# A gated two-layer block: the order of the steps between attention and experts, and the engine that copies six weighted sums out of PSUM

## The chip, the cores and the metric

One core of one Trainium2 chip runs the whole program. The metric is the device time of one execution in microseconds (us), as the median of several. Engines are called by their names in the trace: PE (TensorE), DVE (VectorE), ACT (ScalarE), POOL (GpSimd) and SP, whose queue issues nearly all transfers.

## The reference

Eight batches of 128 tokens and 256 features pass through four residual steps. In numbers: B = 8, 16 heads of 8 in the second attention, 8 experts of width 176 with two chosen per token, and a shared expert of width 704.

```python
x = x + tanh(g_xattn[0]) * long_convolution_mixer(layernorm(x), k, bias, ctx, ctx)
x = x + tanh(g_ffn[0])   * quantised_mlp(layernorm(x), kernel, bias)
x = x + tanh(g_xattn[1]) * attention(layernorm(x), ctx, mask, mask, Wq, bq, Wk, bk, Wv, bv)
x = x + tanh(g_ffn[1])   * experts(layernorm(x), ...)
# attention, per batch and head: queries and keys are the 256 feature columns
dot  = (q.T @ k) / sqrt(8), masked;  out = v @ softmax(dot).T * mask
# experts: softmax router, the two largest of eight renormalised
out = sum_e combine[e] * ((silu(x @ w_gate[e]) * (x @ w_up[e])) @ w_down[e])
out = out + sigmoid(x @ shared_gate_w) * ((silu(x @ sw_gate) * (x @ sw_up)) @ sw_down)
```

## The kernel before, in words

Every engine has a program written out by hand; the order of its instructions is the order of the code, and engines meet only by semaphores. The change touches the second half: the attention of the third step, and the way into the experts.

**Attention.** The work is cut into 16 octets (`o`), two to a batch; an octet is eight heads. For an octet PE computes the products that DVE reduces to row maxima (`max_pair`, two octets ahead, four per octet, L1224; DVE `maximum`, L927), folds the maxima into the queries (`add_max`, L1246), computes eight scores (`score`, L1263), and weighs the values with the exponentials (`weigh`, L1278, half an octet at a time). ACT takes the exponentials from the scores (`exp_head`, L440) and the turned queries (`take_q2`, L446). Scores and turned queries share PSUM banks 4, 5 and 7 in turn, so a score waits until the exponential of the use three before has read its bank. The weighed sums of a batch collect in bank 6. For batches 0 to 5 `take_ov` (L934, on DVE) copies them to `OV`, a part of tile `T`; SP then writes them to DRAM (`regroup`), reads the softmax sums back, DVE takes reciprocals (`reciprocal_of`), SP sends those through DRAM too (`give_back`), and POOL adds the batch to `X` (`add_attention`, L642 to L644). SP's queue is in order: `regroup(b)`, with its wait for the write, stands ahead of `give_back(b - 1)`. Batches 6 and 7 go without DRAM: ACT copies them in two parts (`take_parts`, L454), DVE finishes them (`finish`, L941 to L943; `invert`, L949).

**The passage to the experts.** Each batch needs its statistics (`sums_of`, `variance` on DVE), a power for the inverse deviation (`power`, POOL, L534), and a normalisation into `XN` (`normalise`, L668). PE turns `XN` (`turn_x`, L1334; the first four batches inside octet 14 as `turn_early`), DVE copies it to `XT` (`take_x`, L980) and splits it into a high and a low part `XTH`, `XTL`, PE computes router logits (`logits`, L1345), DVE ranks them (`route`, `expert_weights`, L987 to L1010), and PE turns the resulting weights (`turn_weights`, L1351), which DVE splits (`split_weights`). Tokens go in two groups: t = 0 is batches 0 to 3, t = 1 is batches 4 to 7.

**Experts.** Hidden units go in 17 chunks of 128. Each chunk and group needs `products` (twelve matmuls, L1374 to L1376), `factors` (one, L1382), DVE's `multiply_gates` and `low_hidden`, ACT's `act_silu` and `act_hi`, and `down` (twelve matmuls, L1391 to L1393) into banks 0 to 3, which `clear` (L1356) zeroes first. Chunk weights land in `WST` and are split into `WHI` and `WLO`: the first three chunks wholly by POOL (`split_ahead`), the fourth's high part by ACT and its low part by POOL (`split_low(3, 3)`).

Of the kernel before, what the change touches and what calls it, by code (L numbers as in the profile page):

```python
# [26 lines left out]
def flamingo_program(nc, x, ctx, ctxT, mask, maskT, kpad, skip, gains, kern, biasq, wqkvT, bqk, bv,  # L27
# [5 lines left out]
    with stack:  # L33
# [306 lines left out]
        def _(act):  # L340
# [101 lines left out]
            def take_q2(o):  # L442
# [3 lines left out]
                act.activation(Q2[:, o % 2, :, :].rearrange("p a l -> p (a l)"), PS[:, turn_bank(use_of_max(o)), :], ACT.Copy).then_inc(S["q2_done"], 1)  # L446

            def take_parts(b):

                act.wait_ge(S["pv_done"], 4 * b + 4)  # L450
                need(act, "od_out", 32 * BD)
                need(act, "swap_done", b - BD)
                for e in range(2):
                    act.activation(OV[0][:, e * L:(e + 1) * L], PS[:, 6, e * L:(e + 1) * L], ACT.Copy, scale=side[:, 1 - e:2 - e]).then_inc(S["parts_done"], 1)  # L454
# [3 lines left out]
            for o in range(NO):  # L458
                for i in range(3):
                    exp_head(o, i)  # L460
                if o == NO - 2:
                    take_parts(B - 2)
                exp_head(o, 3)
                exp_head(o, 4)
                if o + 1 < NO:
                    take_q2(o + 1)
                exp_head(o, 5)
                exp_head(o, 6)
                exp_head(o, 7)
# [37 lines left out]
            def act_chunks(i, first=False, last=False):  # L507
                for m in range(8):
# [4 lines left out]
                    elif m == 6 or (m == 7 and not last):  # L513
                        split_w(i + 1, m - 6)
                    if first and m == 3:
                        router_exp(1)
                    act_silu(i, m)
                    if first and m in (1, 2):
                        turned_high(m + 1, slice(4, 7) if m == 1 else slice(7, 8))
                    act_hi(i, m)  # L520

# [9 lines left out]
        def _(pool):  # L531
# [138 lines left out]
            for o in range(NO - 2):  # L670
# [16 lines left out]
                if o == 12:  # L687
                    power(8, slice(2, 4))
                    normalise(8, range(2, 4))
                if o == 13:  # L690
                    split_ahead(2)
            add_attention(B - 3)
            add_attention(B - 2)
            power(9, slice(4, 7))
            pool.wait_ge(S["pv_done"], 2 * NO - 2)
            normalise(9, range(4, 7))
            split_low(3, 3)
            add_attention(B - 1)
            power(10, slice(7, 8))
# [11 lines left out]
        def _(dve):  # L711
# [217 lines left out]

            def take_ov(b):  # L930

                dve.wait_ge(S["pv_done"], 4 * b + 4)
                need(dve, "od_out", 32 * (b - 1))
                dve.tensor_copy(OV[b % 2], PS[:, 6, :]).then_inc(S["ov_done"], 1)  # L934

            def finish(b):
# [28 lines left out]
            for o in range(NO - 2):  # L965
                for p in range(4):
                    maximum(o + 2, p)
                    if o % 2 == 0 and o > 0 and p == 0:
                        take_ov(o // 2 - 1)
                    if o % 2 == 0 and o > 3 and p == 3:  # L970
                        reciprocal_of(o // 2 - 2)
                if o % 2 == 0 and o > 4:
                    sums_of((o - 6) // 2)
                if o in (8, 12):
                    variance(range(o // 2 - 4, o // 2 - 2))

# [62 lines left out]

            reciprocal_of(BD - 1)  # L1040
            finish(B - 2)
            invert(B - 2)
# [4 lines left out]
            after(dve, dve.tensor_copy(token_group(XTH, 0), token_group(XT, 0)), "xth_done", 1)  # L1047
            dve.tensor_tensor(token_group(XTL, 0), token_group(XT, 0), token_group(XTH, 0).bitcast(f32), ALU.subtract).then_inc(S["xtl_done"], 1)
            sums_of(5)
            sums_of(6)  # L1050
            variance(range(4, 7))
            dve.wait_ge(S["router_in"], 32)
            route(0)
            expert_weights(0)
            finish(B - 1)
# [3 lines left out]
            invert(B - 1)  # L1059
            low_hidden(0, 0)  # L1060
            take_x(2, slice(4, 7), banks(2, 2)[:, 0:768])
            multiply_gates(0, 1)
            sums_of(7)
            variance(range(7, 8))
            low_hidden(0, 1)
            take_x(3, slice(7, 8), PS[:, 3, 256:512])
            gate_hidden(0, 2)
            route(1)
            expert_weights(1)
            gate_hidden(0, 3)  # L1070
            split_weights(1)
# [13 lines left out]
        def _(pe):  # L1085
# [328 lines left out]
            clear(0)  # L1414
            pe.wait_ge(S["ov_done"], B)
            products(0, 1, 0)
            pe.wait_ge(S["cbt_done"], 2)
            factors(0, 0, 0)
            turn_x([(k, b, place(3 * k + b - 4)) for k in range(2) for b in range(4, 7)])
            factors(0, 1, 0)  # L1420
            down(0, 0, 0)
            gate_up(0, 2, 0)
            turn_x([(k, 7, place(6 + k)) for k in range(2)])
            down(0, 1, 0)
            logits(1)
            gate_up(0, 3, 0)
            down(0, 2, 0)
            turn_weights(1)
            pe.wait_ge(S["xtl_done"], 3)
            products(0, 4, 1)  # L1430
            down(0, 3, 0)
            pe.wait_ge(S["cbt_done"], 4)
# [96 lines left out]
```

## Time and profile before

| | |
|---|---|
| median of 3 runs | 388.95 us (388.81 to 391.35) |
| the profiled execution | 391.5 us, span 389.7 us |
| PE, busy share of the span | 359.5 us, 92% |
| DVE | 280.5 us, 72% |
| ACT | 171.1 us, 44% |
| POOL | 145.5 us, 37% |
| mean granted clock of PE | 0.966 of full |

The span runs from the first to the last instruction of the profiled execution; the time is what the device reports for the same execution. All starts further down count from the start of the span. The octets lie between about 130 and 224 us, the experts behind them. A busy share is an average over stages with different limits, so the waits inside a stage say more than these figures.

### The profile page before, as it was taken

The numbers are of one execution on the slowest core, as the hardware profiler recorded it, in microseconds if no ns is written. First come the engines' busy times: TensorE is split into PE (matmuls) and PEld (weight loads), VectorE is DVE, ScalarE is ACT, GpSimd is POOL, SyncE is SP. The second block draws the span as 40 slices with busy tenths as digits, with TensorE's granted clock in tenths as the row PEclk, the third lists the DMA queues.
The fourth block names the chain that finished last, engine by engine and source line by source line (L and its number), as shares of the span: only waits on it lengthen the run. The fifth ranks groups of instructions, "written<-read, shape, count | busy, mean of one in ns | idle before, by whom it ended". The sixth has DMA issues, their size and how long they took to land.

```text
span 389.7 us, 6580 instructions
## 1 busy us (share of the span) xinstructions
PE 359.5 (92%) x2410; PEld 248.4 (64%) x2414; DVE 280.5 (72%) x435; ACT 171.1 (44%) x308; POOL 145.5 (37%) x165
## 2 busy tenths in 40 slices
PE   6999999858579999999999977999999999999993
PEld 4644445624123666666765555888888888888863
DVE  4999998998876999999996686764454445444445
ACT  3500003654123598888887433534324522443320
POOL 1685896650222001266554964204201410330100
PEclk9899999978989999999998889999999999999998
DMA  7816223370046101111132210003300310120003
GB/s 272 267 40 189 48 74 94 128 286 0 1 164 217 41 8 37 46 58 58 45 103 82 62 41 6 2 0 98 95 2 12 126 50 0 50 93 0 2 0 108
DMA packets 21099, 29.27 MB, mean 75 GB/s; under 512 B 4424, under 2 KB 14160, under 8 KB 20944
## 3 DMA queue, kind: packets, MB, share of 16 engines
q1 hardware_dynamic: 20064, 28.37, 22.9%
q10 hardware_dynamic: 1008, 0.54, 0.5%
q8 instruction: 17, 0.28, 0.3%
q14 instruction: 10, 0.08, 0.1%
HBM read 19.76 MB, written 2.85 MB: 58 GB/s over the span
## 4 chain that ended last, share of the span: by engine, by line
PE 65%; DVE 18%; DMA 7%; POOL 4%; issue 3%; SPq 1%; ACT 1%; DVEq 0%; POOLq 0%
PE PS L1374 7%; PE PS L1375 7%; PE PS L1376 7%; PE PS L1278 5%; PE PS L1263 4%; PE PS L1393 4%; PE PS L1392 4%; PE PS L1391 4%; PE PS L1224 4%; PE PS L1174 3%; PE PS L1123 2%; PE PS L1124 2%; PE PS L1127 2%; DMA VA<-ctxT_in 2%; DVE negm L927 2%
## 5 line engine op out<-in xcount | busy, mean ns | idle before, releaser
L927 DVE TENSOR_REDUCE negm<-PS 128x4 f32<-128x1024 f32 x64 | 75.2, 1217 | 6.7 <-PE PS L1224 6.7
L651 POOL TENSOR_TENSOR KS<-C,QS 128x768 fp32r<-128x768 f32 x17 | 31.3, 1843 | 100.6 <-ACT QS L492 100.4
L505 ACT ACTIVATE QS<-osb 128x512 fp32r<-128x512 f32 x33 | 20.8, 631 | 79.0 <-DVE osb L1031 79.0
L1028 DVE TENSOR_TENSOR KVP<-KVP,PS 128x512 f32<-128x512 f32 x33 | 22.7, 688 | 44.8 <-PE PS L1376 42.2
L1374 PE MATMUL PS<-HI,QS 128*128 128x512 f32 x128 | 51.3, 401 | 0.5 <-DVE FX L943 0.5
L1375 PE MATMUL PS<-LO,QS 128*128 128x512 f32 x128 | 50.7, 396 | 0.0
L1376 PE MATMUL PS<-HI,KS 128*128 128x512 f32 x128 | 50.3, 393 | 0.0
L1391 PE MATMUL PS<-QS 128*128 128x256 f32 x128 | 36.3, 284 | 2.3 <-DVE KS L1038 2.3
L1038 DVE TENSOR_TENSOR KS<-osb,QS 128x512 fp32r<-128x512 f32 x33 | 22.8, 691 | 21.6 <-ACT QS L505 21.6
L440 ACT ACTIVATE KVP<-PS 128x512 f32<-128x512 f32 x64 | 34.1, 599 | 8.5 <-PE PS L1263 7.5
L1174 PE MATMUL PS<-kq,identb 128*128 128x512 bf16 x114 | 31.2, 417 | 5.6 <-DVE small L741 4.2
L1392 PE MATMUL PS<-KS,QS 128*128 128x256 f32 x128 | 36.2, 283 | 0.0
L1393 PE MATMUL PS<-QS,KS 128*128 128x256 f32 x128 | 36.2, 283 | 0.0
L1224 PE MATMUL PS<-KS,QS 32*128 32x256 f32 x256 | 34.9, 305 | 1.1 <-DVE negm L927 1.1
L1263 PE MATMUL PS<-Q,KS 32*128 32x256 f32 x256 | 34.8, 329 | 0.9 <-ACT KVP L440 0.7
L557 POOL TENSOR_TENSOR KVP<-VT,VA 128x1024 f32<-128x1024 f32 x15 | 31.1, 2077 | 8.4 <-PE PS L1127 8.3
L1263 PEld LDWEIGHTS PS<-Q,KS 32*128 32x128 f32 x256 | 22.8, 188 | 16.2 <-issue 7.3
L1224 PEld LDWEIGHTS PS<-KS,QS 32*128 32x128 f32 x256 | 25.2, 183 | 5.1 <-DVE negm L927 3.3
L1374 PEld LDWEIGHTS PS<-HI,QS 128*128 128x128 f32 x128 | 24.5, 192 | 5.6 <-DVE FX L943 0.9
L1376 PEld LDWEIGHTS PS<-HI,KS 128*128 128x128 f32 x128 | 24.4, 190 | 5.4
L1391 PEld LDWEIGHTS PS<-QS 128*128 128x128 f32 x128 | 24.4, 191 | 4.5 <-issue 3.4
L1375 PEld LDWEIGHTS PS<-LO,QS 128*128 128x128 f32 x128 | 24.6, 192 | 4.0
(213 smaller groups left out, 704.6 us busy)
## 6 DMA issues: line engine op xcount, KB each, us to landing
C<-wpack_in SPq DMA_DIRECT2D x16, 448.0 KB, 3.2
KS<-KVP SPq DMA_DIRECT2D x12, 256.0 KB, 2.7
T<-kpad_in SPq DMA_DIRECT2D x16, 128.0 KB, 3.1
QS<-HI SPq DMA_DIRECT2D x8, 256.0 KB, 2.7
od_dram<-T SPq DMA_DIRECT2D x12, 128.0 KB
X<-x_in SPq DMA_DIRECT2D x2, 512.0 KB, 5.2
VA<-ctxT_in SPq DMA_DIRECT2D x1, 1024.0 KB, 8.4
C<-ctx_in SPq DMA_DIRECT2D x1, 1024.0 KB, 7.0
```

What stands on the lines that cost most here:

```text
L440: act.activation(PR[o % 2][i], PS[:, turn_bank(use_of_score(o, i)), :], ACT.Exp).then_inc(S["p_done"], 1)
L651: pool.tensor_tensor(WLO[r], WST[r % 2][:, 0:768], WHI[r][:, 0:768].bitcast(f32), ALU.subtract).then_inc(S["wlo_done"], 1)
L927: dve.tensor_reduce(negm[:, o % 2, p // 2, g:g + 2, :], banks(g, 2).rearrange("p (g h s) -> p g h s", g=2, h=2), AX.X, ALU.max, negate=Tru ...
L1174: mm(PS[:, bank, :], identb[:, :], kq[:, :, :].rearrange("p k f -> p (k f)"), start=True, stop=True)
L1224: last = mm(PS[:, g, half * L:(half + 1) * L], QS[j][rows, a, b2, half * 128:(half + 1) * 128], KS[j][rows, a, b2, :], start=True, stop=True)
L1263: last = mm(PS[:, bank, k * L:(k + 1) * L], KS[j][rows, a0 + a, b2, k * 128:(k + 1) * 128], Q2[rows, o % 2, a, :], start=True, stop=True)
L1374: mm(o, WHI[r][:, c], xh[:, k, :, :], start=(k == 0), stop=False)
L1375: mm(o, WHI[r][:, c], xl[:, k, :, :], start=False, stop=False)
L1376: last = mm(o, WLO[r][:, c], xh[:, k, :, :], start=False, stop=(k == 1))
L1391: mm(o, HHI[m % 2][:, c], WHI[r][:, 512:768], start=False, stop=False, skip_group_check=True)
L1392: mm(o, HHI[m % 2][:, c], WLO[r][:, 512:768], start=False, stop=False, skip_group_check=True)
L1393: last = mm(o, HLO[m % 2][:, c], WHI[r][:, 512:768], start=False, stop=False, skip_group_check=True)
```

## The change

ACT takes the six `take_ov` copies from DVE, each after the third exponential of an even octet. The rest re-sorts the passage. DVE does the statistics of batch 3, the variance of batches 2 and 3 and, in POOL's place, their normalisation after its last maximum; the first route comes ahead of the statistics of batches 5 and 6; PE delays its wait for the last sums and its turns of batches 4 to 7, and draws products ahead of factors and down products; POOL splits the third chunk's weights one octet earlier, and the fourth chunk's low part after adding batch 7; ACT takes the gates ahead of the copies of turned rows and of the second router exponential.

```diff
--- before.py
+++ after.py
@@ -445,6 +445,12 @@
                 need(act, "e_ps", 8 * (o - 1))
                 act.activation(Q2[:, o % 2, :, :].rearrange("p a l -> p (a l)"), PS[:, turn_bank(use_of_max(o)), :], ACT.Copy).then_inc(S["q2_done"], 1)
 
+            def take_ov(b):
+
+                act.wait_ge(S["pv_done"], 4 * b + 4)
+                need(act, "od_out", 32 * (b - 1))
+                act.activation(OV[b % 2], PS[:, 6, :], ACT.Copy).then_inc(S["ov_done"], 1)
+
             def take_parts(b):
 
                 act.wait_ge(S["pv_done"], 4 * b + 4)
@@ -460,6 +466,8 @@
                     exp_head(o, i)
                 if o == NO - 2:
                     take_parts(B - 2)
+                elif o % 2 == 0 and o > 0:
+                    take_ov(o // 2 - 1)
                 exp_head(o, 3)
                 exp_head(o, 4)
                 if o + 1 < NO:
@@ -512,12 +520,16 @@
                         split_w(i, m + 2)
                     elif m == 6 or (m == 7 and not last):
                         split_w(i + 1, m - 6)
+                    if not (first and m == 3):
+                        act_silu(i, m)
+                    if first and m == 2:
+                        turned_high(2, slice(4, 7))
+                    act_hi(i, m)
+                    if first and m == 2:
+                        act_silu(i, 3)
+                        turned_high(3, slice(7, 8))
                     if first and m == 3:
                         router_exp(1)
-                    act_silu(i, m)
-                    if first and m in (1, 2):
-                        turned_high(m + 1, slice(4, 7) if m == 1 else slice(7, 8))
-                    act_hi(i, m)
 
             act_chunks(0, first=True)
             with act.Fori(1, NCH // 4 - 1) as i:
@@ -685,17 +697,15 @@
                     split_ahead(1)
                     clear(CBT[1])
                 if o == 12:
-                    power(8, slice(2, 4))
-                    normalise(8, range(2, 4))
-                if o == 13:
                     split_ahead(2)
+            power(8, slice(2, 4))
             add_attention(B - 3)
             add_attention(B - 2)
             power(9, slice(4, 7))
             pool.wait_ge(S["pv_done"], 2 * NO - 2)
             normalise(9, range(4, 7))
+            add_attention(B - 1)
             split_low(3, 3)
-            add_attention(B - 1)
             power(10, slice(7, 8))
             normalise(10, range(7, 8))
             for n, b in enumerate((slice(4, 7), slice(7, 8))):
@@ -927,12 +937,6 @@
                 dve.tensor_reduce(negm[:, o % 2, p // 2, g:g + 2, :], banks(g, 2).rearrange("p (g h s) -> p g h s", g=2, h=2),
                                   AX.X, ALU.max, negate=True).then_inc(S["s_used"], 1)
 
-            def take_ov(b):
-
-                dve.wait_ge(S["pv_done"], 4 * b + 4)
-                need(dve, "od_out", 32 * (b - 1))
-                dve.tensor_copy(OV[b % 2], PS[:, 6, :]).then_inc(S["ov_done"], 1)
-
             def finish(b):
 
                 sums, inv = FX[b % 2][:, 0:L], OV[1][:, 0:L]
@@ -965,14 +969,12 @@
             for o in range(NO - 2):
                 for p in range(4):
                     maximum(o + 2, p)
-                    if o % 2 == 0 and o > 0 and p == 0:
-                        take_ov(o // 2 - 1)
                     if o % 2 == 0 and o > 3 and p == 3:
                         reciprocal_of(o // 2 - 2)
-                if o % 2 == 0 and o > 4:
+                if o in (6, 8, 10):
                     sums_of((o - 6) // 2)
-                if o in (8, 12):
-                    variance(range(o // 2 - 4, o // 2 - 2))
+                if o == 8:
+                    variance(range(2))
 
             def take_x(n, b, src):
 
@@ -1038,6 +1040,11 @@
                 dve.tensor_tensor(HLO[m % 2], HH[m % 2], HHI[m % 2].bitcast(f32), ALU.subtract).then_inc(S["hlo_done"], 1)
 
             reciprocal_of(BD - 1)
+            sums_of(3)
+            variance(range(2, 4))
+            dve.wait_ge(S["rstd_done"], 8)
+            for b in range(2, 4):
+                dve.tensor_scalar(XN[:, b, :], X[:, b, :], mv[:, b, 0:1], rstd[:, b:b + 1], ALU.subtract, ALU.mult).then_inc(S["xn_done"], 1)
             finish(B - 2)
             invert(B - 2)
             sums_of(4)
@@ -1046,28 +1053,29 @@
             take_x(1, slice(0, 4), banks(2, 2))
             after(dve, dve.tensor_copy(token_group(XTH, 0), token_group(XT, 0)), "xth_done", 1)
             dve.tensor_tensor(token_group(XTL, 0), token_group(XT, 0), token_group(XTH, 0).bitcast(f32), ALU.subtract).then_inc(S["xtl_done"], 1)
+            dve.wait_ge(S["router_in"], 32)
+            route(0)
+            expert_weights(0)
             sums_of(5)
             sums_of(6)
             variance(range(4, 7))
-            dve.wait_ge(S["router_in"], 32)
-            route(0)
-            expert_weights(0)
             finish(B - 1)
             dve.wait_ge(S["cbt_zero"], 3)
             split_weights(0)
             multiply_gates(0, 0)
             invert(B - 1)
             low_hidden(0, 0)
+            multiply_gates(0, 1)
+            low_hidden(0, 1)
             take_x(2, slice(4, 7), banks(2, 2)[:, 0:768])
-            multiply_gates(0, 1)
             sums_of(7)
             variance(range(7, 8))
-            low_hidden(0, 1)
+            gate_hidden(0, 2)
             take_x(3, slice(7, 8), PS[:, 3, 256:512])
-            gate_hidden(0, 2)
+            multiply_gates(0, 3)
             route(1)
+            low_hidden(0, 3)
             expert_weights(1)
-            gate_hidden(0, 3)
             split_weights(1)
             for m in range(4, 8):
                 gate_hidden(0, m)
@@ -1412,22 +1420,24 @@
             products(0, 0, 0)
             turn_weights(0)
             clear(0)
-            pe.wait_ge(S["ov_done"], B)
             products(0, 1, 0)
             pe.wait_ge(S["cbt_done"], 2)
+            pe.wait_ge(S["ov_done"], B)
             factors(0, 0, 0)
+            factors(0, 1, 0)
+            products(0, 2, 0)
             turn_x([(k, b, place(3 * k + b - 4)) for k in range(2) for b in range(4, 7)])
-            factors(0, 1, 0)
             down(0, 0, 0)
-            gate_up(0, 2, 0)
+            factors(0, 2, 0)
+            products(0, 3, 0)
             turn_x([(k, 7, place(6 + k)) for k in range(2)])
             down(0, 1, 0)
             logits(1)
-            gate_up(0, 3, 0)
+            factors(0, 3, 0)
             down(0, 2, 0)
-            turn_weights(1)
             pe.wait_ge(S["xtl_done"], 3)
             products(0, 4, 1)
+            turn_weights(1)
             down(0, 3, 0)
             pe.wait_ge(S["cbt_done"], 4)
             clear(1)
```

The order lists below print instructions in program order; `[waits ...]` are semaphores, `x3` repetitions. Line numbers of the changed kernel are some ten higher than those of before.

ACT in an even octet, before: eight exponentials (`osb`, `CG`, `XN` take them) and the turned queries.

```order
L440 ACTIVATE osb<-PS 128x512 [waits pv_done,e_ps]
L440 ACTIVATE osb<-PS 128x512 [waits e_ps] x3
L440 ACTIVATE CG<-PS 128x512 [waits pv_done,e_ps]
L446 ACTIVATE Q2<-PS 128x512 [waits e_ps,aux_ps]
L440 ACTIVATE CG<-PS 128x512 [waits e_ps] x2
```

Now the copy of the batch before (`T<-PS`) stands among them:

```order
L440 ACTIVATE osb<-PS 128x512 [waits pv_done,e_ps]
L440 ACTIVATE osb<-PS 128x512 [waits e_ps] x2
L452 ACTIVATE T<-PS 128x512 [waits pv_done]
L440 ACTIVATE osb<-PS 128x512 [waits e_ps]
L440 ACTIVATE CG<-PS 128x512 [waits pv_done,e_ps]
L446 ACTIVATE Q2<-PS 128x512 [waits e_ps,aux_ps]
```

The copy moved between the third and fourth exponential, with a wait on the weighing (`pv_done`).

POOL from octet 12 on, before: power and normalisation of batches 2 and 3, then the maxima's negation (`NM`), the addition of batch 4 (`CT`, then `X<-X,CT`), and the split of the third chunk (`QS2`, `KS2`).

```order
L534 TENSOR_TENSOR rstd<-ve,mhalf 128x2 [waits var_done]
L668 TENSOR_SCALAR XN<-X,mv,rstd 128x256 [waits rstd_done]
L668 TENSOR_SCALAR XN<-X,mv,rstd 128x256
L628 CAST NM<-negm 128x2x4x2 [waits aux_ps,s_used]
L629 TENSOR_TENSOR NM<-negm,NM 128x2x4x2 [waits nm_done]
L642 TENSOR_TENSOR CT<-CT 128x256 [waits rd_in0,vn_in0]
L643 TENSOR_TENSOR CT<-CT,MB 128x256 [waits x3_done]
L644 TENSOR_TENSOR X<-X,CT 128x256 [waits x3_done]
L657 CAST QS2<-C 128x896 [waits w_in0,e_ps]
L651 TENSOR_TENSOR KS2<-C,QS2 128x768 [waits whi_done]
L642 TENSOR_TENSOR OT<-OT 128x256 [waits rd_in1,vn_in1]
L643 TENSOR_TENSOR OT<-OT,MB 128x256 [waits x3_done]
```

Now:

```order
L669 CAST QS2<-C 128x896 [waits w_in0,e_ps]
L663 TENSOR_TENSOR KS2<-C,QS2 128x768 [waits whi_done]
L640 CAST NM<-negm 128x2x4x2 [waits aux_ps,s_used]
L641 TENSOR_TENSOR NM<-negm,NM 128x2x4x2 [waits nm_done]
L654 TENSOR_TENSOR CT<-CT 128x256 [waits rd_in0,vn_in0]
L655 TENSOR_TENSOR CT<-CT,MB 128x256 [waits x3_done]
L656 TENSOR_TENSOR X<-X,CT 128x256 [waits x3_done]
L546 TENSOR_TENSOR rstd<-ve,mhalf 128x2 [waits var_done]
L654 TENSOR_TENSOR OT<-OT 128x256 [waits rd_in1,vn_in1]
```

The split moved ahead of the addition of batch 4, the power behind it, and the normalisations are gone from POOL.

DVE at the end of octet 13, before: the last four maxima, the last reciprocals, and the finish of batch 6.

```order
L927 TENSOR_REDUCE negm<-PS 128x4 [waits nm_done,s_ps]
L927 TENSOR_REDUCE negm<-PS 128x4 [waits s_ps] x3
L955 RECIPROCAL rc<-dc 128x32 [waits rd_out,dc_in1]
L941 STREAM_SHUFFLE T<-T 128x512 [waits parts_done]
L942 SCALAR_TENSOR_TENSOR T<-PS,side,T 128x256 [waits swap_done]
L943 SCALAR_TENSOR_TENSOR FX0<-PS,side,T 128x256
```

Now:

```order
L937 TENSOR_REDUCE negm<-PS 128x4 [waits nm_done,s_ps]
L937 TENSOR_REDUCE negm<-PS 128x4 [waits s_ps] x3
L959 RECIPROCAL rc<-dc 128x32 [waits rd_out,dc_in1]
L727 BN_STATS bst<-X 128x6 [waits x3_done]
L732 BN_AGGR mv<-bst 128x2 [waits dstep]
L732 BN_AGGR mv<-bst 128x2
L735 TENSOR_SCALAR ve<-mv 128x2 [waits dstep]
L1047 TENSOR_SCALAR XN<-X,mv,rstd 128x256 [waits rstd_done]
L1047 TENSOR_SCALAR XN<-X,mv,rstd 128x256
L945 STREAM_SHUFFLE T<-T 128x512 [waits parts_done]
```

Statistics, variance and two normalisations, with a wait for POOL's power (`rstd_done`), stand ahead of the finish of batch 6 (`STREAM_SHUFFLE`).

## Rows read from the trace of the kernel before

**Rows 1.** Busy time by engine over octets: us, PE, PEld, DVE, ACT, POOL, clock, DMA share.

```profile
143.60:149.09 5.49, 5.49 (x70) 3.67 (x70) 4.93 (x5) 4.70 (x10) 0.91 (x4) 1.00 0.17 51
149.09:154.49 5.40, 5.40 (x71) 3.68 (x70) 5.09 (x5) 4.71 (x10) 0.45 (x2) 1.00 0.11 27
...
181.71:187.58 5.87, 5.58 (x71) 3.68 (x70) 5.63 (x6) 4.82 (x10) 3.16 (x5) 1.00 0.16 42
```

**Rows 2.** Timeline, octet 4: start, us, engine, line, operation, count. ACT, then DVE.

```profile
153.11 1.08 ACT L440 ACTIVATE osb<-PS 128x512 f32<-128x512 f32 x2
...
154.29 0.60 ACT L440 ACTIVATE osb<-PS 128x512 f32<-128x512 f32 x1
154.78 0.59 ACT L440 ACTIVATE CG<-PS 128x512 f32<-128x512 f32 x1
155.35 0.60 ACT L446 ACTIVATE Q<-PS 128x512 fp32r<-128x512 f32 x1
...
154.03 0.68 DVE L934 COPY T<-PS 128x512 f32<-128x512 f32 x1
```

**Rows 3.** The same stretch on TensorE: scores and weighing.

```profile
155.43 0.38 PE L1263 MATMUL PS<-Q,KS 32*128 32x256 f32 x2
...
156.56 0.42 PE L1278 MATMUL PS<-osb,CT 128*32 128x256 f32 x4
```

**Rows 4.** Chain of waits that ended last: start, us, what.

```profile
198.67 0.53 SPq L297
199.24 6.05 DMA od_dram<-T
...
209.97 2.47 DMA CT<-rd_dram
...
256.43 0.47 PE PS L1356 x2
```

**Rows 5.** Timeline of POOL around the passage.

```profile
203.46 0.73 POOL L534 TENSOR_TENSOR rstd<-ve,mhalf 128x2 f32<-128x2 f32 x1
...
212.57 0.73 POOL L642 TENSOR_TENSOR CT<-CT 128x256 f32<-128x256 f32 x1 [4.08 <-DMA CT<-rd_dram]
...
214.19 0.73 POOL L644 TENSOR_TENSOR X<-X,CT 128x256 f32<-128x256 f32 x1
...
215.88 1.83 POOL L651 TENSOR_TENSOR KS<-C,QS 128x768 fp32r<-128x768 f32 x1
...
237.81 0.98 POOL L642 TENSOR_TENSOR FX<-FX 128x256 f32<-128x256 f32 x1 [6.52 <-DVE FX L949]
```

**Rows 6.** Timeline of DVE: one early line, then the passage.

```profile
116.26 1.38 DVE L734 TENSOR_SCALAR XN<-X,mv,rstd 128x256 f32<-128x256 f32 x4 [1.12 <-POOL rstd L534]
...
211.39 0.72 DVE L941 STREAM_SHUFFLE T<-T 128x512 f32<-128x512 f32 x1
...
212.94 1.74 DVE L949 RECIPROCAL FX<-T 128x256 f32<-128x256 f32 x1
...
215.30 1.21 DVE L980 COPY VT<-PS 128x1024 f32<-128x1024 f32 x1
...
218.29 1.62 DVE L1048 TENSOR_TENSOR LO<-VT,HI 128x1024 fp32r<-128x1024 f32 x1
...
224.54 0.20 DVE L987 COPY LG<-PS 128x36 f32<-128x36 f32 x1
...
228.42 0.44 DVE L1010 TENSOR_TENSOR CB<-EX,small 128x32 f32<-128x32 f32 x1
```

**Rows 7.** TensorE at the first transposes of normalised rows.

```profile
212.32 0.66 PE L1334 MATMUL PS<-ident,XN 128*128 128x128 f32 x4
```

**Rows 8.** Busy time in stretches of the passage, columns as in the first group.

```profile
230.30:233.70 3.40, 3.22 (x8) 2.56 (x9) 2.07 (x4) 0.00 (x0) 0.98 (x1) 0.50 0.34 104
223.90:227.00 3.10, 3.10 (x18) 2.17 (x12) 2.86 (x12) 1.79 (x5) 2.12 (x2) 1.00 0.00 0
...
236.00:238.30 2.30, 0.09 (x1) 0.00 (x0) 2.30 (x3) 1.11 (x2) 0.49 (x1) 1.00 0.00 0
```

## The prediction, made before the changed kernel was run

> **What bounds the kernel now.** I read the chain of waits first, then the busy time of single octets, then the timelines of each engine where the chain leaves TensorE. The chain is TensorE's in nearly all of the attention and in the whole expert loop. An octet takes 5.40 us with TensorE busy throughout, or 5.49 where DVE also copies the sums [rows 1]. The exception is the passage between them. There the chain leaves TensorE at 198.67, when SP sends the sums of batch 5 off; that write takes 6.05 us, SP's queue holds batch 4's reciprocals back behind it, and POOL can add batch 4 only at 212.57, after 4.08 us of waiting [rows 4, 5]. From there the chain runs over POOL and DVE to the router's weights, and TensorE leads it again for good a little later. At 256.43 it clears the banks of the second token group [rows 4]; what follows is dense and the same in both kernels. So I count the change by two questions: what it does per batch in the attention, and when that clear comes.
>
> **The copies.** Taken from DVE: six copies of 0.68 [rows 2]. DVE is not the bound of an octet: the octet with the copy is only 0.09 longer [rows 1]. Given to ACT: six copies; ACT takes 0.59 to 0.60 for a 512-column read of PSUM, started every 0.48 when nothing is waited for (1.08 for two, less 0.60) [rows 2]. ACT works 4.70 of 5.49 us [rows 1], so it has room in sum, but not at this place. The copy stands after the third exponential (start 153.59), so it starts at 154.07, after the weighing it waits for; the fourth starts at 154.55 instead of 154.29, the fifth at 155.04 instead of 154.78 and ends at 155.63. Queued behind it is that fifth exponential, and TensorE's seventh score waits for its bank: it began at 155.43, 0.06 after the exponential's end at 155.37 [rows 2, 3], and now could at 155.69. Behind the score stand the fourth maximum's products, the last score and the weighing at 156.56 [rows 3]. The turned queries (155.35) slip by 0.17, and their user by less. Bounds per batch: minus 0.09 (TensorE absorbs all and DVE's share goes) and plus 0.26 (nothing absorbed). The products of the fourth maximum had waited on DVE anyway for a part of that time, so I take plus 0.12. Five batches lie ahead of the sixth copy, from which the chain leaves: **plus 0.6**, bounds minus 0.5 and plus 1.3. The sixth copy itself ends at the same time on either engine, within 0.1. In octet 9 TensorE lost 0.29 to DVE's statistics [rows 1]; that stays, since the copy before it was absorbed in waiting.
>
> **The tiles of batches 2 and 3.** POOL did their power and two normalisations inside octets 12 and 13; the power took 0.73 [rows 5]. Now DVE takes statistics and variance after the last maximum, POOL the power, DVE the two normalisations. POOL's power now stands behind its addition of batch 4, which comes at 212.57 and ends at 214.92 [rows 5]. So the power ends at about 215.7, and DVE, at 0.35 for a tile (1.38 for four) [rows 6], is done at 216.35. Queued behind this wait on DVE is the finish of batch 6, which began at 211.39 [rows 6]; on TensorE the transposes that read these tiles stand ahead of the last two scores of octet 14, and they began at 212.32 [rows 7]. TensorE then stands still for some 3.5 us, and ACT with it. This is the new wait, and the POOL cast and subtraction that moved ahead (the latter 1.83 at 215.88 [rows 5]) gain nothing there, as they only shorten what follows batch 4.
>
> DVE's chain from there: finish of batch 6 is 1.6 (211.39 to about 213.0), so 218.0; reciprocal 1.74, so 219.7; one statistic, 220.1; from the copy at 215.30 to the end of the low part at 219.91 are 4.6, so 224.7; route and weights from 224.54 to 228.86 are 4.3, so the weights are ready at 229.0 [rows 6]. They came at 228.86. The old chain got there over POOL's additions of batches 5 and 6, the new one over DVE, and the two are level: **plus 0.1**.
>
> **Behind the weights.** In this reading, DVE's statistics for batches 5 and 6 (0.9) stand behind the weights now, so batch 7's finish ends at 231.5 and the split of the turned weights at 232.9. TensorE runs the first products (about 2.8 at full clock, 12 matmuls, as in the 3.1 us stretch [rows 8]) from 227.4, turns the weights at 230.2, and goes on with the second products, which no longer wait for the finish, until 233.9. Next come: 0.7 of waiting for the first hidden product (DVE at 235.0), the third products until 237.8, six transposes and the first down product until 240.1, one factor. The fourth products wait 1.0: their low weights are now POOL's step after adding batch 7. That addition starts after DVE's reciprocal (236.7), takes 2.6 (0.98 and twice 0.74 with gaps [rows 5]), and the subtraction 1.83 brings 241.3. The products end at 244.1, the last transposes do not wait, then a down product, logits, a factor and a down product until 249.2, products of the fifth chunk until 252.0. The weights of the second group wait for their route, which now starts behind the hidden product of chunk 3 (248.7), so they are ready at 253.3: 1.4 of waiting. A down product later, at 255.4, comes the clear. It came at 256.43: **minus 1.0**, with the 0.1 above in it. What this gains is the 2.3 us gap at 236.0 and the stretch from 230.30 at half clock, whose 12 products cost 1.6 more than at full [rows 8]; what it pays back are the waits just listed.
>
> **The clock.** The granted clock was 0.50, the lower of the two levels, from 230.30 to 233.70, and 1.00 from 223.90 to 227.00; ahead of the low stretch TensorE had waited twice [rows 8]. The new wait of 3.5 us is longer than those. At the lower level the work from 216.1 on (transposes, three scores, two weighings) would take about twice as long, but the logits have 1.4 of slack against DVE; worked through, the clear comes between 0 and 1.45 later. I take **plus 1.0**. The Trainium skill (TensorE: Matmul & The Clock Gate, What's actually happening) has it that the low clock is the default and activity releases it; by that rule the upper end, plus 1.45, would hold, and a second low stretch later would be no surprise. The rows above agree on the order of waiting and falling.
>
> **The sum.** Profiled execution: span 389.7, time 391.5. Plus 0.6, minus 1.0, plus 1.0 is 392.1. That execution stands 2.55 over the median of 388.95. I take 1.6 of it to be the half-clock stretch, which the minus 1.0 already counts as gone; a run near the median has no such stretch to gain back. So from the median: 388.95 plus 0.6, minus 1.0, plus 1.6, plus 1.0 is 391.15, rounded **391.2**. If the median does hold that stretch, it is 389.55.
>
> **The rivals.** (1) *The clock stays low.* After TensorE's stop a second low stretch falls on the products behind 230, as in the profiled run: another 1.6. With the upper bound of the copies (0.7 more) and of the clock (0.45) this gives 393.9, over 1% slower; it decides from 1.6 us on and needs both. For it: three and a half idle us against the short ones that sufficed before. Against: products are the densest work there. (2) *No stop.* If batch 4's reciprocals land before TensorE comes to those transposes, the later times all come 3.35 earlier, with no lower clock: 391.2 less 3.35 less 1.0 is 386.9. For it: a write alone takes less than the 6.05 us seen beside a weight load. Against: SP's order is untouched, and a faster TensorE widens the gap. (3) *ACT has the room.* The score absorbs the shift (minus 0.5 in all instead of plus 0.6) and the clock stays full: 391.2 less 1.1 less 1.0 is 389.1. For it: ACT's 0.8 of idle time per octet. Against: the 0.06 between exponential and score. (4) The copies don't leave DVE's path, or the passage is bound elsewhere: then 389, as (3).
>
> **How the numbers follow.** The forecast has 0.45, (1) 0.15, (2) 0.12, (3) and (4) together 0.28. No measurement of this kernel tells less than about 1%, here 385.1 to 392.8, from no change. The forecast's own range is 389.6 to 392.8. The range for 8 in 10 leaves out the far ends of (1) and (2): 387.2 to 393.8. Slower by over 1%: 0.16, nearly all of it (1). Faster by over 1%: 0.04, if (2) holds and the waits behind the weights close as well. Within: 0.80.
>
> **What would show it.** In the profile after: ACT's copy after the third exponential of even octets, and TensorE's seventh score about 0.25 later against the weighing; octets of about 5.5; POOL's power of two tiles behind the addition at about 212.6 and DVE's normalisations waiting for it; TensorE idle until about 216 in octet 14 and the granted clock behind it; the fourth products waiting for POOL's subtraction; the second turn of the weights waiting for DVE; the clear at about 255.4 to 257. I am wrong if TensorE does not stop in octet 14, or if the octets with the copy take 5.40.

## The result: about 2% slower

The changed kernel took 397.87 us (median of 4 runs, 396.46 to 402.1), the kernel before 389.88 in the same job (4 runs, 388.81 to 391.35): a ratio of 1.022 with a 95% interval of 1.0132 to 1.0309: slower clear of the scatter, though whether by more than 2% is not settled. The prediction was 391.2, its range ended at 393.8; it is wrong by 4 us beyond the range. The profiled execution took 397.2, span 395.4. Some executions of a kernel run slow, at a lower granted clock (one of the kernel before took 399.15 where its median is 391.29): the medians below hold them, the ratios leave them out.

**The octets.** Busy time by engine over octets 4 and 5 of the changed kernel, then three stretches of its passage; columns as in [rows 1]. These answer to [rows 1, 8].

```profile
142.78:148.33 5.55, 5.55 (x71) 3.86 (x70) 4.81 (x4) 4.91 (x11) 0.91 (x4) 1.00 0.16 50
148.33:153.72 5.39, 5.39 (x71) 3.67 (x70) 4.71 (x4) 4.79 (x10) 0.44 (x2) 1.00 0.09 27
210.60:214.70 4.10, 0.14 (x2) 0.00 (x0) 0.43 (x2) 0.69 (x2) 2.85 (x4) 0.84 0.37 112
213.40:233.90 20.50, 18.48 (x110) 11.32 (x111) 12.83 (x33) 7.07 (x15) 6.61 (x10) 0.50 0.09 30
233.90:262.20 28.30, 25.20 (x146) 20.85 (x145) 20.85 (x40) 10.98 (x17) 12.46 (x11) 1.00 0.05 17
```

The first column after the colon is length, then PE, PEld, DVE, ACT, POOL. ACT has 11 instructions in the octet with the copy and DVE one less than in [rows 1]; the octet takes 5.55 where it took 5.49, one without a copy 5.39. The cost of a copy is visible and small. The third line is the stop: TensorE does 0.14 us of work in 4.1. The fourth is what the forecast did not have: from 213.40 to 233.90 the granted clock is 0.50, the lower of the two levels, though TensorE counts as busy for 18.48 of 20.50.

**The copy on ACT**, its timeline in octet 4; it answers to [rows 2].

```profile
153.37 0.62 ACT L452 ACTIVATE T<-PS 128x512 f32<-128x512 f32 x1
153.84 0.63 ACT L440 ACTIVATE osb<-PS 128x512 f32<-128x512 f32 x1
154.32 0.65 ACT L440 ACTIVATE CG<-PS 128x512 f32<-128x512 f32 x1
```

The copy (L452) and the exponentials behind it start 0.47 to 0.48 apart, as forecast. The fifth exponential ends at 154.97.

**The stop.** POOL around it, then DVE, then TensorE; answers to [rows 5 to 7]. In brackets stand the idle time before and what ended it.

```profile
211.23 0.72 POOL L654 TENSOR_TENSOR CT<-CT 128x256 f32<-128x256 f32 x1 [3.24 <-DMA CT<-rd_dram]
212.03 0.72 POOL L655 TENSOR_TENSOR CT<-CT,MB 128x256 f32<-128x256 f32 x1
212.83 0.72 POOL L656 TENSOR_TENSOR X<-X,CT 128x256 f32<-128x256 f32 x1
213.51 0.73 POOL L546 TENSOR_TENSOR rstd<-ve,mhalf 128x2 f32<-128x2 f32 x1
```

```profile
214.27 0.74 DVE L1047 TENSOR_SCALAR XN<-X,mv,rstd 128x256 f32<-128x256 f32 x2 [5.84 <-POOL rstd L546]
...
226.84 0.20 DVE L989 COPY LG<-PS 128x36 f32<-128x36 f32 x1 [4.71 <-PE PS L1353]
```

```profile
210.30 0.44 PE L1342 MATMUL PS<-ident,XN 128*128 128x128 f32 x2
214.74 0.80 PE L1342 MATMUL PS<-ident,XN 128*128 128x128 f32 x2 [4.00 <-DVE XN L1047]
...
217.96 1.94 PE L1286 MATMUL PS<-osb,OT 128*32 128x256 f32 x16
...
223.15 3.58 PE L1353 MATMUL PS<-rt,VT 128*128 128x9 f32 x16
```

Read downwards, this is one chain: the reciprocals of batch 4 land, POOL adds them (three instructions), only then raises the variances of batches 2 and 3 to their power, DVE normalises, TensorE transposes. Each release carries the name of the engine before it. Behind it 16 weighings take 1.94 us; in a run below (e4) with the clock at full level the same 16 take 1.07. The DVE line at 226.84 takes the first logits (L1353): DVE had waited 4.71 us for TensorE to finish them.

**The chain of waits**, start, us and what; it answers to [rows 4].

```profile
198.76 4.80 DMA od_dram<-T
...
208.66 2.44 DMA CT<-rd_dram
...
261.84 0.73 PE PS L1364 x2
```

The clear of the second group's banks (last line) came at 256.43 before, now at 261.84. That is 5.4 of the 5.7 us between the two profiled executions; from that clear to the end of the span it is 133.2 to 133.6 us in all kernels run here. Nearly all of the loss lies ahead of that line.

**The waits** of TensorE from 208 to 262: us in total, times, longest.

```profile
PE PS L1342 <- DVE XN L1047: 4.0, 1, 4.0
PE PS L1382 <- issue: 1.3, 1, 1.3
PE PS L1359 <- DVE CB L1012: 1.0, 1, 1.0
PE PS L1382 <- DVE osb L1033: 0.7, 1, 0.7
...
```

The last three are those forecast behind the router's weights: at 1.0 for POOL's low part (it shows as "issue"; e10 takes it away), 1.4 for the second weights and 0.7 for the first hidden product.

### The profile page after: what moved, and what is told of

The parts are those of the page before. It is cut to its first block, busy times and chain, and to the rows that moved or that the text cites. A ratio compares the mean times of both kernels' runs of the same rounds, so it can differ in the third digit from the quotient of the medians.

```text
span 395.4 us, 6581 instructions
## 1 busy us (share of the span) xinstructions
PE 363.6 (92%) x2410; PEld 252.0 (64%) x2414; DVE 278.8 (71%) x431; ACT 172.6 (44%) x314; POOL 141.8 (36%) x163
## 4 chain that ended last, share of the span: by engine, by line
PE 69%; DVE 19%; DMA 4%; issue 2%; ACT 2%; POOL 2%; SPq 1%; DVEq 0%; POOLq 0%
PE PS L1382 7%; PE PS L1383 7%; PE PS L1384 7%; PE PS L1286 7%; PE PS L1271 6%; PE PS L1401 4%; PE PS L1400 4%; PE PS L1399 4%; PE PS L1232 4%; PE PS L1131 2%; PE PS L1135 2%; PE PS L1132 2%; DVE bst L727 2%; PE PS L1182 2%; PE PS L1390 2%
## 5 line engine op out<-in xcount | busy, mean ns | idle before, releaser
L1040 DVE TENSOR_TENSOR KS<-osb,QS 128x512 fp32r<-128x512 f32 x33 | 24.5, 741 | 21.7 <-ACT QS L513 21.6
L1271 PE MATMUL PS<-Q,KS 32*128 32x256 f32 x256 | 38.6, 338 | 0.9 <-ACT KVP L440 0.7
L1271 PEld LDWEIGHTS PS<-Q,KS 32*128 32x128 f32 x256 | 24.6, 192 | 16.9 <-issue 7.6
L1182 PE MATMUL PS<-kq,identb 128*128 128x512 bf16 x114 | 29.9, 404 | 5.6 <-DVE small L751 4.2
L1232 PEld LDWEIGHTS PS<-KS,QS 32*128 32x128 f32 x256 | 26.1, 183 | 3.9 <-DVE negm L937 2.7
L1033 DVE TENSOR_TENSOR osb<-KVP,PS 128x512 f32<-128x512 f32 x33 | 22.7, 687 | 4.9 <-PE PS L1390 3.0
```

Of the source, the lines that this page charges most:

```text
L1182: mm(PS[:, bank, :], identb[:, :], kq[:, :, :].rearrange("p k f -> p (k f)"), start=True, stop=True)
L1232: last = mm(PS[:, g, half * L:(half + 1) * L], QS[j][rows, a, b2, half * 128:(half + 1) * 128], KS[j][rows, a, b2, :], start=True, stop=True)
L1271: last = mm(PS[:, bank, k * L:(k + 1) * L], KS[j][rows, a0 + a, b2, k * 128:(k + 1) * 128], Q2[rows, o % 2, a, :], start=True, stop=True)
```

## The experiments

Theory A: the stop comes from POOL's power standing behind the addition of batch 4, and the time is lost twice, in the stop and in the low clock behind it. Rival B: the clock is a bystander; the order behind the weights or ACT's copies cost the time. The runs were made in three jobs, in which the kernel before had medians of 391.93 (e1 to e4), 391.29 (e5 to e8) and 391.53 (e9 to e12). The changed kernel itself ran only in the job of the result, where the kernel before had 389.88, so a difference between it and a run below compares two jobs. Each verdict therefore rests on the ratio to the kernel before of the same job as well, and on where the clear comes in the profile.

**e1, the power first.** In POOL's program of the changed kernel:

```diff
+                if o == 13:
+                    power(8, slice(2, 4))
                 if o % 2 == 1 and o > 4:
                     add_attention((o - 5) // 2)
...
-            power(8, slice(2, 4))
```

> The changed kernel with one move: POOL's power for batches 2 and 3 stands ahead of its addition of batch 4 instead of behind it. Theory (the stop of TensorE in octet 14, 4.2 us from 210.6 to 214.7, and the granted clock of 0.50 that follows it from 213.4 to 233.9 are the loss): the stop goes, the clock is low for at most a few us, and the time falls by 7 to 10 us, to 387 to 391, at or under the kernel before. Rival A (the loss lies in the re-sorted steps behind the router's weights): the stop goes but the time falls by under 2 us, to 395 or more. Rival B (the clock falls because of the sparse work of octets 14 and 15, not because of the stop): the time falls by about the 4.2 us of the stop alone, to about 393, and the clock is still low for over 15 us.

389.6 us (10 runs), ratio 0.9971 [0.9931, 1.001]: 8.3 less than the changed kernel, 2.5% by the ratios. POOL's timeline, then the busy time of three stretches:

```profile
208.59 0.73 POOL L546 TENSOR_TENSOR rstd<-ve,mhalf 128x2 f32<-128x2 f32 x1 [0.52 <-DVE ve L736]
212.12 0.74 POOL L654 TENSOR_TENSOR CT<-CT 128x256 f32<-128x256 f32 x1 [2.81 <-DMA CT<-rd_dram]
```

```profile
208.00:213.00 5.00, 4.66 (x39) 3.36 (x39) 4.06 (x11) 4.45 (x10) 1.60 (x4) 1.00 0.37 111
216.70:226.90 10.20, 9.52 (x58) 6.40 (x58) 8.71 (x25) 4.27 (x10) 6.19 (x8) 0.50 0.10 37
247.50:250.90 3.40, 3.40 (x15) 3.11 (x14) 3.16 (x10) 2.77 (x5) 0.00 (x0) 0.50 0.00 0
```

The power now runs before the wait, and TensorE is busy for 4.66 of 5.00 us where it stood still. The clock still falls, for 10.2 us instead of 20.5 (TensorE busy 9.52 of them), and once more at 247.5: it needs no stop of microseconds for that. The expectation's time came, its "at most a few us" of low clock did not. The clear is at 254.92.

**e2, the copies alone**, and **e3, the passage alone.** The first is the kernel before with ACT's copy in place of DVE's, the second the changed kernel with DVE's:

```diff
+                elif o % 2 == 0 and o > 0:
+                    take_ov(o // 2 - 1)
...
-                    if o % 2 == 0 and o > 0 and p == 0:
-                        take_ov(o // 2 - 1)
```

> The kernel before with the six copies on ACT and nothing else changed. From the octets of the changed kernel (5.56 with the copy against 5.48 before): six times 0.07, so 0.3 to 0.6 us slower than before, about 390.3. Rival (a later sixth copy holds the chain through DRAM, or the clock falls in another place): 392 or more. If ACT's copies explained the loss it would be near 397.

> The changed kernel with the six copies back on DVE. If the passage holds the loss: about 397.4, within 1 us of the changed kernel, with the stop in octet 14 and the long stretch at clock 0.50. If the copies on ACT hold it: about 390.

e2: 390.8 (10 runs), ratio 0.9981 [0.9942, 1.002]. e3: 398.17 (4 runs), 1.0198 [1.0122, 1.0274]. The passage alone makes the whole loss; the copies can't be told from nothing. Octets with the copy on ACT take 5.54 to 5.55 in e2, on DVE 5.49 in e3. The stop of e3 is 4.9 us and its low stretch as long as in the changed kernel:

```profile
214.00:234.50 20.50, 18.33 (x109) 11.28 (x110) 12.68 (x33) 6.93 (x15) 6.61 (x10) 0.50 0.10 30
```

**e4, the stop filled.** The changed kernel with 18 dense products of 512 columns, whose results nobody reads, in TensorE's program ahead of the first transposes of octet 14. The stop remains as a delay, but TensorE works through it:

```diff
                 pe.wait_ge(S["s_used"], 4 * NO)
+                if k == 0:
+                    stay_warm(0, 18)
```

> The changed kernel with 18 dense matmuls of no use (512 columns, bank 0, about 0.22 us each) on TensorE ahead of the transposes of octet 14; the wait for the power stays, so the stop is filled, not removed. Theory (low clock after the stop costs the greater part): granted clock stays at 1.00 over most of 213 to 234 and the time falls by 4 to 6 us, to 391 to 393. Rival (the wait itself is the loss, the clock only accompanies it): within 1.5 us of the changed kernel, 396 to 398.

392.75 (10 runs), ratio 1.0036 [1.0001, 1.0071]: 5.1 less than the changed kernel, 1.8% by the ratios, and 5.4 less than e3 of its own job. It stays 3.15 above e1, where the stop is gone: that part is the delay itself. Busy time, then TensorE's timeline:

```profile
213.00:234.00 21.00, 19.62 (x146) 12.62 (x145) 15.95 (x38) 9.21 (x17) 11.96 (x14) 0.92 0.14 46
224.50:227.90 3.40, 3.40 (x32) 1.80 (x36) 3.10 (x12) 1.73 (x5) 0.00 (x0) 0.50 0.00 0
```

```profile
211.48 4.06 PE L1182 MATMUL PS<-kq,identb 128*128 128x512 bf16 x18
...
216.44 0.65 PE L1342 MATMUL PS<-ident,XN 128*128 128x128 f32 x2 [0.68 <-DVE XN L1047]
...
218.55 1.07 PE L1286 MATMUL PS<-osb,OT 128*32 128x256 f32 x16
```

Nearly the same window has a mean clock of 0.92, with one low stretch of 3.4 us, and 146 instructions (some of them filler) instead of 110. The clear is at 257.11, though these transposes were released 1.7 later than in the changed kernel. From that release to the clear it is 40.7 us, against 47.1: 6.4 us for the clock in these two profiles, 5.1 in the medians. Of the 6.4, 5.7 lie ahead of the first products (11.96 us from the release in e4, 17.70 in the changed kernel).

**e5, the power late in the kernel before.** The same wait put into the old order:

```diff
-                if o == 12:
+                if o == 13:
                     power(8, slice(2, 4))
                     normalise(8, range(2, 4))
-                if o == 13:
                     split_ahead(2)
```

> The kernel before with one move: POOL's power and its two normalisations for batches 2 and 3 stand behind its addition of batch 4 (octet 13) instead of in octet 12; nothing else. Theory (the place of that step behind a wait for DRAM makes the stop, and the stop brings the long low clock): TensorE stands still from about 212 to 218 in octet 14, longer than in the changed kernel since POOL normalises slower than DVE, a stretch of over 10 us at clock 0.50 follows, and the time is 7 to 11 us over the kernel before, so 397 to 402. Rival (the loss needs the rest of the re-sorted passage): under 4 us over it.

397.26 (4 runs), ratio 1.0154 [1.0073, 1.0235]. Waits of TensorE and three stretches:

```profile
PE PS L1333 <- POOL XN L668: 5.3, 2, 4.6
```

```profile
213.50:223.70 10.20, 7.34 (x48) 3.78 (x48) 4.75 (x5) 2.48 (x5) 9.85 (x10) 0.50 0.16 58
223.70:227.20 3.50, 3.11 (x30) 2.45 (x22) 1.52 (x9) 1.25 (x3) 2.25 (x4) 0.99 0.02 5
227.20:234.00 6.80, 6.51 (x41) 3.71 (x42) 4.37 (x15) 4.08 (x10) 4.37 (x5) 0.50 0.00 0
```

One moved step makes a stop, 17.0 us of low clock in two stretches up to 234, and 6 us, without anything else of the change; 7 to 11 had been expected. The clock came back at 223.7 in the middle of weighings of 32 columns, with no dense product near: those start at 231.79.

**e6, the rest of the change without its stop and its copies**: e1 with DVE's copies.

> The changed kernel with POOL's power ahead of the addition of batch 4 and the six copies back on DVE: the re-sorted passage alone, without the stop. By the octets (5.56 against 5.49) it is 0.4 us faster than the same kernel with ACT's copies (389.6), so 388.5 to 390, and 1 to 3 us faster than the kernel before. Rival (the copies on DVE also delay the maxima at the end of the attention): same or slower than with ACT's copies.

387.28 (10 runs), ratio 0.9924 [0.9884, 0.9965], below the 388.5 to 390 expected; the clear at 251.99, a low stretch of 6.8 us left (216.8 to 223.6). The re-sorted passage gains about 3 us by the ratio once the power is out of its way.

**e7, the filler behind the stop.** The same 18 products, but after the stop, ahead of the weighing of octet 14. If the low level ran its time whatever TensorE did, this would leave it as it is.

```diff
+                if o == NO - 2:
+                    stay_warm(0, 18)
                 weigh(o, 0)
```

> The changed kernel with the same 18 dense matmuls of no use behind the stop, ahead of the first weighing of octet 14, instead of ahead of it. Theory (the clock stays low so long because the work behind the stop is sparse: scores of 32 rows, weighings of 32 columns, logits of 9): the granted clock rises to 1.00 while the filler runs or right behind it, by about 225, against 233.9; the time, with 4 to 8 us of filler on the path and 4 to 5 us of half clock saved, is 395 to 401. Rival (once fallen after such a stop the clock stays low for about 20 us whatever runs): low until about 234 and a time of 402 or more.

400.12 (4 runs), ratio 1.0198 [1.0101, 1.0296]. Busy time, then TensorE:

```profile
212.30:222.50 10.20, 6.46 (x18) 3.41 (x20) 7.16 (x11) 1.19 (x2) 7.42 (x10) 0.50 0.28 90
222.50:229.40 6.90, 6.90 (x67) 4.05 (x64) 0.57 (x1) 2.06 (x4) 0.00 (x0) 0.99 0.01 2
229.40:236.20 6.80, 6.12 (x44) 3.26 (x44) 4.63 (x20) 3.21 (x9) 0.75 (x1) 0.50 0.00 0
```

```profile
219.32 5.43 PE L1182 MATMUL PS<-kq,identb 128*128 128x512 bf16 x17 [0.33 <-issue]
```

The clock rises at 222.5, within the filler, and falls again at 229.4 with TensorE busy all the while: on scores, weighings of 32 columns and logits of 9. That the filler ended the low level is likely but not shown: the stretch lasted 10.2 us where the changed kernel's and e3's lasted 20.5, but e5's lasted 10.2 as well, without filler. The filler did not pay: by the ratios e7 is level with the changed kernel, and from the release (215.71) to the clear (264.38) it is 48.7 us against 47.1, as part of the filler itself runs at the low level in the way of the chain (17 of its products take 5.43 us, 18 took 4.06 in e4).

**e8 and e9, small fillers where TensorE has short waits.** 3 such products ahead of the seventh score of octet 15 and 5 ahead of the first logits, in e1 (e8) and e6 (e9). **e12** puts the same into the kernel before.

```diff
+                if o == NO - 1:
+                    stay_warm(0, 3)
                 score(o, 6)
...
+                if t == 0:
+                    stay_warm(0, 5)
```

> The first experiment's kernel (power ahead of the addition) with two small fillers on TensorE in octet 15: five dense matmuls ahead of the first logits and three ahead of the seventh score, where it waits about 1 and 0.7 us. That kernel's clock was still 0.50 from 216.7 to 226.9. Theory (sparse work and short waits lower the clock there): the low stretch shrinks to 3 to 4 us or goes and the time falls by 1 to 3 us, to 387 to 388.5. Rival (that stretch is hidden behind DVE's chain, or the fillers are too few): within 0.7 us of 389.6.

> The re-sorted passage with POOL's power ahead of the addition of batch 4, copies on DVE, and the eight small filler matmuls of the ACT variant. That kernel alone ran at 387.3 with the clock at 0.50 from 216.8 to 223.6; with the fillers the stretch should shrink or go. If the clock costs there: 386 to 387. If that stretch is hidden behind DVE: 387 to 388.

> The kernel before with the same eight small filler matmuls in octet 15 and nothing else: a control. Its passage is led by POOL and DVE until the router's weights, so the fillers should do nothing there: within 1 us of the kernel before. If low clock in octet 15 cost it time, it is 1 to 3 us faster, and then part of the gain of the filled kernels isn't the order's.

e8: 388.43 (4 runs), 0.9882 [0.9785, 0.998]. e9: 388.28 (12 runs), 0.9916 [0.9875, 0.9956]; its profiled execution (386.33) has no low stretch in the passage, that of e8 one of about 3.4 us. e12: 391.49 (12 runs), 0.9992 [0.9962, 1.0023]. The fillers alone do nothing for the old order; e9 is not below e6 in the median and level with it by the ratio, so that they help the new one is not shown.

**e10 and e11, two of the new waits.** e10 is e9 with POOL's low part of the turned weights ahead of its addition of batch 7, for the wait of 1.3; e11 is e10 with the factor of chunk 3 ahead of the second logits, so that DVE gets to its second route earlier, for the wait of 1.0:

```diff
+            split_low(3, 3)
             add_attention(B - 1)
-            split_low(3, 3)
...
+            factors(0, 3, 0)
             logits(1)
-            factors(0, 3, 0)
             down(0, 2, 0)
```

> The same, with POOL's subtraction for the fourth chunk ahead of its addition of batch 7 again, as before the change. TensorE waited 1.3 us for it ahead of the fourth products. If this wait is on the path: 0.8 to 1.3 us faster than without the move. Rival (batch 7's addition is then later by nothing, as POOL waits for DVE's reciprocal anyway, but the following turns of batch 7 or the second weights wait instead): under 0.4 us.

> The same as the split-first kernel, with the factor of chunk 3 ahead of the second logits instead of behind them. DVE's second route stood behind the hidden product that waits 1.7 us for this factor, and TensorE waited 1.0 to 1.4 us for the second weights. Expected: 0.7 to 1.4 us faster than the split-first kernel. Rival (the route needs the logits, which now come 0.2 us later, and ACT's exponentials with their table load set the end): under 0.4 us.

e10: 389.48 (12 runs), 0.9916 [0.9877, 0.9955]. e11: 386.51 (6 runs), 0.9881 [0.9826, 0.9936], the lowest median of all, 5 us below the kernel before in its job (1.2% by the ratio). Waits of TensorE in e9 and e11:

```profile
PE PS L1387 <- issue: 1.3, 1, 1.3
PE PS L1364 <- DVE CB L1013: 1.0, 1, 1.0
PE PS L1387 <- DVE osb L1034: 0.7, 1, 0.7
...
```

```profile
PE PS L1387 <- DVE osb L1034: 0.7, 1, 0.7
PE PS L1358 <- DVE VT L983: 0.6, 1, 0.6
PE PS L1345 <- POOL XN L672: 0.6, 1, 0.6
...
PE PS L1364 <- DVE CB L1013: 0.2, 1, 0.2
```

e10 trades the 1.3 for waits of 0.6 and 0.8 elsewhere, and first products to clear stay at 28.7 us in both; its ratio is that of e9, so the rival of its expectation holds and the 0.8 to 1.3 did not come. e11 cuts the 1.0 to 0.2, and that stretch falls to 27.7; its gain of 0.35% over e10 by the ratios lies within both intervals.

## Why the prediction was wrong, step by step

- **The copies**, forecast plus 0.12 per batch. Measured 0.06 to 0.07 (5.55 against 5.48 to 5.49), some 0.4 in all: within the bounds, and e2 can't tell it from nothing.
- **The stop in octet 14**, forecast as 3.5 us, for the reason that was named. Measured 4.0, and e1 shows the cause by taking it away. It ended 1.6 earlier than forecast (release 214.74 for 216.35), mostly as the DMA write that leads the chain took 4.80 us instead of the 6.05 of [rows 4].
- **Behind the weights**, forecast 28.0 us from the first products to the clear (227.4 to 255.4), where 32.4 had been (224.05 to 256.43). Measured 29.4, with waits of 0.7, 1.3 and 1.0 for 0.7, 1.0 and 1.4. The gain is real: e6 has it, with 29.0.
- **The clock, the step that failed.** It was sized at plus 1.0, at most 1.45, and 1.6 more in the first rival. Measured: 5.1 in the medians (e4), 6.4 between the profiles. Two assumptions were wrong. The first was the length: the low stretch of [rows 8] lasts 3.4 us and I took that for how long one lasts, but this one went on for 20.5. The second was that the logits' slack of 1.4 against DVE would hide it. DVE was done with its low part at 222.12, ahead of the forecast 224.7, and then waited 4.71 us for TensorE: the chain ran over the slowed work, weighings 1.94 for 1.07, logits 3.58 for the 1.95 of the kernel before. Router weights came at 231.4 for 229.0, first products at 232.4 for 227.4.
- **The base.** The 1.6 added for a half-clock stretch that "a run near the median" does not have is not borne out. The kernel before has three low stretches in its passage, that of [rows 8] and the two below, the profiles of e2 and e12 have two each, and its medians in the later jobs (391.29 to 391.93) lie at its profiled execution of 391.5:

```profile
206.40:209.80 3.40, 3.40 (x31) 1.46 (x34) 1.81 (x3) 1.35 (x3) 0.78 (x3) 0.50 0.20 48
220.00:223.40 3.40, 3.11 (x28) 1.69 (x32) 0.43 (x1) 1.81 (x4) 3.17 (x5) 0.50 0.15 62
```

- **The rivals.** The first named a low level that stays, but put its second stretch behind 230, at 1.6, and needed two further bounds to reach 393.9. "No stop" (386.9) lay 2.7 below e1, where the low level came without a stop, and 0.4 below e6; both kernels reach it by another order, not by earlier reciprocals.

In one sum, by the profiles: release of the transposes to clear was forecast as 40.05 (216.35 to 256.4) and took 47.1, plus 7.05, of which 6.65 lie ahead of the first products. The earlier release gives 1.6 back, which leaves the clear 5.4 later than forecast. Between forecast 392.1 and measured 397.2 of the profiled execution are 5.1; the 392.1 also holds the copies' 0.6, which the 256.4 leaves out, and the changed kernel took 0.3 more behind the clear.

By the Trainium skill (TensorE: Matmul & The Clock Gate, What's actually happening) low is the default and activity releases the clock. I had cited it and then priced the fall as a dip that ends by itself. The trace agrees in part: behind the stop the granted clock stayed at 0.50 for 20.5 us and came back 1.5 us into the first products. But the profile's busy share does not tell this activity: TensorE counted as busy for 18.48 of the 20.5, and in e5 and in the kernel before (at 209.8) the clock came back within weighings.

What stays open: what ends a low stretch. It lasted 3.4, 6.8, 10.2 or 20.5 us in these profiles, one profile for each kernel. Longer stretches went with a stop and thin work behind it, but e10 and e11 have one of about 3.4 us where e9, with the same fillers, has none. Medians of 4 to 12 runs don't separate e6, e8 and e9.

## What to carry to other kernels

Before a small step moves down an in-order queue, ask what the instruction ahead of it waits for: POOL's 0.73 us power behind an addition that waits for DRAM stopped TensorE for 4 us. Price a stop of TensorE at more than its own length: of the 8.3 us here, 5.1 came from the low clock behind it. If only thin work follows, take as the upper bound that all of it, up to the next dense products, runs at half clock, and ask which engine then waits for it. If the stop can't be removed, dense throwaway products in it are worth trying (5.1 us here); behind it they brought nothing.

## What the runs showed of the hardware that was not expected

A busy TensorE is no guard for its clock: it stayed at 0.50 for 20.5 us with 18.48 of them busy, and fell in e7 at 229.4 after 6.9 us of uninterrupted work (67 instructions), with matmuls of 32 rows, 32 columns and 9 columns. Nor does such work always keep it low: it came back within weighings of 32 columns at 223.7 in e5 and at 209.8 in the kernel before. In e4, with dense products in the stop ahead of the same work, there was one low stretch of 3.4 us instead of the 20.5; in e9, which has no stop and eight small fillers, there was none.
